# Scores and row maxima of the first two tiles moved ahead of the other tokens' transpositions, in a fused attention and expert layer on eight cores

## The chip, the cores and the metric

The kernel runs on one Trainium2 chip, on all 8 of its cores. Each core computes one of the 8 batch elements from inputs of its own and weights that are the same everywhere; the cores exchange nothing. The metric is the device time of the slowest core in microseconds.

In the text, PE is TensorE (matmuls), ACT is ScalarE, DVE is VectorE, POOL is GpSimd and SP is the queue that issues most transfers. Each engine executes its own instruction list in the written order and waits on semaphores where it needs another's result.

## The reference

Per core, x is 512 tokens by 128 channels.

```python
h = _layernorm(x) * (1 + ca) + sa
xq, xk, xv = h @ wq.T, h @ wk.T, h @ wv.T        # 512 x 1024 each
xq = xq.reshape(16, 512, 64)                      # a plain reshape: "head" g is tokens 32g..32g+31, cut into 16 chunks of 64
scores = softmax(einsum('hid,hjd->hij', xq, xk) / 8)
out = einsum('hij,hjd->hid', scores, xv).reshape(512, 1024)
x = x + ga * (out @ wo.T)
h = _layernorm(x) * (1 + cb) + sb
x = x + gb * (h + two shared experts(h) + the best two of eight routed experts(h), weighted)
```

The factors `sa, ca, ga, sb, cb, gb` come from `silu(c) @ wmod`. Because the reshape is plain, one group of 32 tokens yields a full 512 by 512 score matrix of its own, and groups do not depend on one another.

## The kernel before

**Tiles and slots.** The 512 tokens are four quads of 128, each of four groups. A group's score matrix is four tiles of 128 rows by 512, so there are 64 tiles. The attention is a software pipeline written out by hand: a loop over slots `k` (`LAST = 97` of them) stands once in each engine's list, and slot `k` works on the scores of tile `k`, the transposition of tile `k-5` and so on, and at fixed slots on the projections of the next quad. From slot 66 on, the expert units are mixed in. Nothing is scheduled by a program: the order in the code is the order on the engine.

**One tile.** `pe_score` makes two matmuls (`KH` and `KL`, the rounded part and the remainder of the keys) into one of three banks `bank_s`. DVE takes the negated row maximum (`tensor_reduce` into `nmax`), ACT the exponential with its row sum (`act_score`), DVE the reciprocal of the sum, POOL the scaling (L755), PE the transposition (`pe_turn`, L323), ACT the copy into `PT` (L505), PE the products with V (L405). Score `k` needs the exponential `k-3` to have freed its bank.

**Projections.** `pe_qk(quad, f)` multiplies for one half of K (`f` 0, 1) or Q (`f` 2, 3). ACT copies the rounded part in two pieces (`act_qk`, L482), and DVE writes the remainder in two pieces (`dve_qk`, L565). Each DVE piece waits for its ACT piece. The keys of quad 0 go another way (`pe_first_k`, `act_first_k`, `dve_first_k`), with four pieces.

**The start.** Only quad 0 is normalized, transposed and projected at first. Behind the projections of quad 0, DVE normalizes quads 1 to 3 (`normalized(q)`, L921), PE transposes them in one go (L852) and ACT writes them as `hT` (L890). The projection of quad 1 (`pe_qk(pe, 1, 0)`) needs that; it stands in slot 0. Tiles 0 and 1 read only the first half of Q (`f` 2), tiles 2 and 3 the second (`f` 3). Bank `bank_yu` holds the first half of Q's projection, `bank_o` the second, `bank_t0` the transpositions of quads 1 to 3.

**In slots 1 to 5** there is more that is done once: V of quad 0 (slots 1 and 2, PE L292, DVE L576), the matmul for the modulation in slot 3 (PE L863, ACT L901) and a small one in slot 5 (PE L866) that waits for the copy of L901, because both write `bank_yu`.

Of the kernel before, what the change touches and what calls it, by code (L numbers as in the profile page):

```python
# [100 lines left out]
def program(nc, dram):  # L101
    with ExitStack() as ctx:
# [96 lines left out]
        def wait(eng, s, count):  # L199

            if count > 0:
                eng.wait_ge(s, count)
# [93 lines left out]
        def pe_score(pe, k):  # L296
            if k < TILES:
                quad, kq = divmod(k, KQ)
                par, slot, i = quad % 2, kq // IT, k % IT
                if k == 0:  # L300
                    pe.wait_ge(part_lo, 6)
                if k == 2:
                    pe.wait_ge(part_lo, 8)
                if quad and kq == 0:
                    pe.wait_ge(part_lo, 8 * (quad + 1))
                    pe.wait_ge(k_copied, 64 * quad)
                wait(pe, exp_done, k - RING_S + 1)
                for part in (KH, KL):
                    mm = pe.matmul(bank_s[k % RING_S][:], Q[:, par, slot, i * P:(i + 1) * P], part[:, par, slot, :],  # L309
                                   start=(part is KH), stop=(part is KL))  # L310
                mm.then_inc(s_done, 1)
# [68 lines left out]
                mm.then_inc(logit_done, 1)  # L380

        def pe_slot(pe, k):
            pe_score(pe, k)
            pe_values(pe, k)
            pe_turn(pe, k)
            pe_products(pe, k)
            pe_tail(pe, k)
            pe_project(pe, k)
            pe_out(pe, k)
            for u in units_at(k):  # L390
                pe_unit(pe, u)
# [130 lines left out]
        def act_slot(act, k):  # L522
            act_out(act, k)
            act_turn(act, k)
            act_project(act, k)
            act_score(act, k)
            quad = tail_quad(k, 3)
            if quad is not None:
                act.wait_ge(u_ready, quad + 1)
                act.activation(sq[:], uq[:], ACT.Square, accum_out=ms[:]).then_inc(ms_ready, 1)  # L530
            quad = tail_quad(k, 7)
            if quad is not None:
                act.wait_ge(unT_done, quad + 1)
                act.activation(unH[:, quad * P:(quad + 1) * P], ps_u, ACT.Copy).then_inc(un_hi, 1)
            if k == TILES + 1:
                act.preload_act_table_set("gelu_and_others")
            for u in units_at(k):
                act_unit(act, u)
# [40 lines left out]
        def dve_slot(dve, link, k):  # L579
            p = out_pair(k)  # L580
            if p is not None:
                dve.wait_ge(pv_done, p + 1)
                wait(dve, y_done, p // 2)
                for odd in range(2):
                    o, sums = o_half(0, p, odd)
                    dve.tensor_copy(o, sums).then_inc(o_dve, 1)
            if k < TILES:
                r = k % RING_P
                dve.wait_ge(s_done, k + 1)
                dve.tensor_reduce(nmax[:, r:r + 1], bank_s[k % RING_S][:], AX.X, ALU.max, negate=True  # L590
                                  ).then_inc(max_done, 1)
            quad, kq = divmod(k - QK_LO, KQ)
            if 0 <= quad and quad + 1 < QUADS and kq in QK_AT:
                for odd in range(2):
                    dve_qk(dve, quad + 1, QK_AT.index(kq), odd)
            quad, kq = divmod(k - V_OUT, KQ)
            if 0 <= quad and quad + 1 < QUADS and kq in V_AT:
                for slot in range(2):
                    dve_v(dve, quad + 1, 2 * V_AT.index(kq) + slot)
            if 1 <= k <= TILES:  # L600
                r = (k - 1) % RING_P
                dve.wait_ge(exp_done, k)
                dve.reciprocal(rden[:, r:r + 1], den[:, r:r + 1]).then_inc(rden_done, 1)  # L603
            dve_tail(dve, link, k)
            for u in units_at(k):
                dve_unit(dve, u)
# [222 lines left out]
        @block.tensor  # L829
        def _(pe):  # L830
            pe.wait_ge(const_ready, 1)
            for i in range(WARM):

                pe.transpose(bank_s[0][:, 0:P], ident[:], ident[:])

            pe.wait_ge(silu_ready, 1)
            pe.wait_ge(wmod_loaded[0], 16)
            for k in range(2):
                mm = pe.matmul(ps_modT[:, k:k + 1], wmod[:, k * C:(k + 1) * C], sc[:], start=True, stop=True)
            mm.then_inc(modT_done, 1)  # L840
            pe.wait_ge(z_ready, 1)
            pe.transpose(ps_z[:, 0:P], hT[:, 0, :], ident[:]).then_inc(zT_done, 1)
            for i in range(KEEP_WARM):

                pe.transpose(bank_s[0][:, 0:P], ident[:], ident[:])
            for n in range(4):
                pe_first_k(pe, n)
            for f in range(2, 4):
                pe_qk(pe, 0, f)
            pe.wait_ge(z_ready, QUADS)  # L850
            for q in range(1, QUADS):
                mm = pe.transpose(ps_z[:, q * P:(q + 1) * P], hT[:, q, :], ident[:])  # L852
            mm.then_inc(zT_done, 1)
            for k in range(LAST):
                pe_slot(pe, k)
                if k in FIRST_V_AT:
                    for slot in range(2):
                        pe_v(pe, 0, 2 * FIRST_V_AT.index(k) + slot)
                if k == MOD_AT:

                    pe.wait_ge(wmod_loaded[1], 16)
                    pe.wait_ge(silu_ready, 2)
                    pe.matmul(ps_mod[:], scB[:], wmod[:, 2 * C:6 * C], start=True, stop=True).then_inc(mod_done, 1)  # L863
                if k == MOD_AT + MOD_STEP:
                    pe.wait_ge(mod_out, 1)
                    pe.matmul(ps_mod[:, 0:1], wmod[:, 5 * C:6 * C], sc[:], start=True, stop=True).then_inc(mod_done, 1)  # L866
            for u in LATE_UNITS:
                if u == FRONT_AT:
                    pe.wait_ge(gT_out, 1)
                    pe_back(pe, 0, (0, 1))  # L870
                if u == BACK_AT:
                    pe_back(pe, 0, (2,))
                pe_unit(pe, u)
            pe_back(pe, 0, (3,))
            pe_back(pe, 1, (0, 1, 2, 3))
# [33 lines left out]
        def _(dve):  # L909
# [30 lines left out]
            statistics(3)  # L940
            dve_first_k(dve, 2)
            dve_first_k(dve, 3)
            for q in range(1, QUADS):
                normalized(q)
            for f in range(2, 4):
                for odd in range(2):
                    dve_qk(dve, 0, f, odd)
            for k in range(LAST):
                dve_slot(dve, link, k)
                if k in FIRST_V_AT:  # L950
# [82 lines left out]
```

## Time and profile before

| what | value |
|---|---|
| median of 3 runs | 209.89 us (209.39 to 210.46) |
| the profiled execution's own time | 209.19 us |
| its span, slowest core (core 6) | 207.5 us |
| spans of the other cores | 203.3 to 206.8 us |
| granted TensorE clock, core 6 | 1.000 |
| busy share of the span: PE, ACT, DVE, POOL | 95%, 79%, 75%, 61% |

The span runs from the first to the last instruction on the slowest core; the 1.69 us between it and the execution's own time lie outside of the instructions. A time that the change adds to the span is added to the execution's own time.

### The profile page before, as it was taken

To read this page: it belongs to the slowest core of one execution; us is meant where nothing else is said; L and a number is where in the kernel's file an instruction comes from. 1 tells how busy PE (TensorE), PEld (TensorE's weight loads), DVE (VectorE), ACT (ScalarE), POOL (GpSimd) and SP (SyncE) were. 2 spreads that over 40 slices of the span, in tenths; PEclk is the share of its full clock that TensorE was granted. 3 is DMA by queue.
4 is the path that set the end of the run, shared out by engine and by line. 5 is a ranking of instruction groups with operands and counts; after the bars stand their busy time and mean duration, and the time that the engine had idled before them with its cause. 6 is when DMAs were issued, how large, how long until landed. Compare 5 with 4: busy or idle time off the path is not lost.

```text
span 207.5 us, 4457 instructions; the slowest of 8 cores (203.3 to 207.5 us)
## 1 busy us (share of the span) xinstructions
PE 197.6 (95%) x1484; PEld 158.5 (76%) x1484; DVE 156.3 (75%) x390; ACT 163.7 (79%) x398; POOL 126.7 (61%) x177
## 2 busy tenths in 40 slices
PE   6897999999999999999999999999998999999993
PEld 6795567677687687578677677877988999988792
DVE  1349899999777669887789775746898866699882
ACT  2047789989899679799678987985897999998770
POOL 1412344899998786799778997469188000689400
PEclk9999999999999999999999999999999999999999
DMA  4860059618543124433002031000000008600001
GB/s 67 282 190 0 2 96 193 120 11 194 107 99 103 32 69 103 113 94 104 0 10 91 3 77 29 3 0 3 0 0 0 5 9 219 182 0 2 3 0 52
DMA packets 14023, 13.84 MB, mean 67 GB/s; under 512 B 1576, under 2 KB 10920, under 8 KB 14000
## 3 DMA queue, kind: packets, MB, share of 16 engines
q1 hardware_dynamic: 13424, 13.35, 26.4%
q8 instruction: 12, 0.20, 0.5%
q10 hardware_dynamic: 576, 0.20, 0.4%
q14 instruction: 11, 0.09, 0.2%
HBM read 10.12 MB, written 0.28 MB: 50 GB/s over the span
## 4 chain that ended last, share of the span: by engine, by line
PE 65%; DVE 15%; DMA 9%; ACT 4%; issue 3%; SPq 2%; POOL 2%; DVEq 0%; ACTq 0%
PE bank_o L405 13%; PE bank_s L309 13%; PE bank_t L323 12%; DVE t_KL L701 6%; PE bank_s L423 5%; DMA t_PT<-gates 5%; PE bank_qkv L265 4%; PE bank_yu L360 4%; DMA t_wk<-wkT_dram 3%; PE bank_qkv L292 3%; PE bank_s L278 3%; PE bank_t L450 2%; DVE t_nmax L590 2%; SPq L821 1%; PE bank_qkv L450 1%
## 5 line engine op out<-in xcount | busy, mean ns | idle before, releaser
L755 POOL TENSOR_SCALAR t_prob<-t_prob,t_rden 128x512 f32<-128x512 f32 x64 | 45.3, 710 | 23.6 <-DVE t_rden L603 22.0
L590 DVE TENSOR_REDUCE t_nmax<-bank_s 128x1 f32<-128x512 f32 x64 | 43.8, 685 | 10.8 <-PE bank_s L309 9.7
L701 DVE TENSOR_TENSOR t_KL<-t_prob,t_KH 128x256 fp32r<-128x256 f32 (+1 forms) x68 | 39.2, 598 | 13.3 <-ACT t_KH L557 12.9
L490 ACT ACTIVATE t_prob<-bank_s,t_nmax 128x512 f32<-128x512 f32 x64 | 44.1, 690 | 6.2 <-DVE t_nmax L590 5.4
L505 ACT ACTIVATE t_PT<-bank_t 128x512 f32<-128x512 f32 x64 | 38.2, 598 | 9.3 <-PE bank_t L323 9.0
L548 ACT ACTIVATE t_prob<-bank_s,t_b 128x256 f32<-128x256 f32 (+1 forms) x68 | 34.7, 510 | 8.2 <-PE bank_s L423 7.2
L323 PEld LDWEIGHTS bank_t<-t_ident,t_prob 128*128 128x128 f32 x256 | 30.9, 140 | 10.6 <-POOL t_prob L755 2.1
L323 PE MATMUL bank_t<-t_ident,t_prob 128*128 128x128 f32 x256 | 38.6, 274 | 0.0
L309 PE MATMUL bank_s<-t_KH,t_Q 128*128 128x512 f32 x64 | 31.1, 486 | 1.3 <-DVE t_Q L565 0.9
L405 PE MATMUL bank_o<-t_PT,t_V 128*64 128x256 f32 x256 | 31.2, 385 | 0.0
L557 ACT ACTIVATE t_KH<-t_prob 128x256 fp32r<-128x256 f32 (+1 forms) x68 | 30.3, 447 | 0.0
L309 PE MATMUL bank_s<-t_KL,t_Q 128*128 128x512 f32 x64 | 25.3, 396 | 0.0
L405 PEld LDWEIGHTS bank_o<-t_PT,t_V 128*64 128x64 f32 x256 | 17.0, 136 | 9.5 <-issue 2.0
L997 POOL TENSOR_SCALAR t_PT<-t_PT,t_modT 128x512 f32<-128x512 f32 x8 | 7.1, 900 | 17.6 <-DMA t_PT<-gates 17.6
L309 PEld LDWEIGHTS bank_s<-t_KH,t_Q 128*128 128x128 f32 x64 | 12.3, 192 | 6.0 <-issue 3.1
L423 PE MATMUL bank_s<-t_unH,t_ew1H 128*128 128x256 f32 (+1 forms) x52 | 15.7, 303 | 0.0
L423 PE MATMUL bank_s<-t_unH,t_ew1L 128*128 128x256 f32 (+1 forms) x52 | 15.0, 289 | 0.0
L423 PE MATMUL bank_s<-t_unL,t_ew1H 128*128 128x256 f32 (+1 forms) x52 | 14.9, 286 | 0.0
L603 DVE RECIPROCAL t_rden<-t_den 128x1 f32<-128x1 f32 x64 | 10.0, 157 | 4.7 <-ACT t_prob L490 3.9
L490 ACT ACTIVATION_READ_ACCUMULATOR t_prob<-bank_s,t_nmax 128x1 f32 x64 | 13.1, 204 | 0.0
L309 PEld LDWEIGHTS bank_s<-t_KL,t_Q 128*128 128x128 f32 x64 | 12.2, 191 | 0.3 <-issue 0.2
L423 PEld LDWEIGHTS bank_s<-t_unH,t_ew1H 128*128 128x128 f32 x52 | 9.9, 190 | 0.1
(217 smaller groups left out, 426.8 us busy)
## 6 DMA issues: line engine op xcount, KB each, us to landing
t_raw<-w1r_dram SPq DMA_DIRECT2D x8, 256.0 KB, 2.9
t_raw<-w2r_dram SPq DMA_DIRECT2D x8, 256.0 KB, 3.8
t_PT<-gates SPq DMA_DIRECT2D x8, 256.0 KB, 6.9
t_KH<-t_KH SPq DMA_DIRECT2D x6, 256.0 KB, 3.0
t_KL<-t_KL SPq DMA_DIRECT2D x6, 256.0 KB, 4.0
t_wk<-wkT_dram SPq DMA_DIRECT2D x2, 256.0 KB, 7.3
t_wq<-wqT_dram SPq DMA_DIRECT2D x1, 512.0 KB, 9.1
t_wv<-wvT_dram SPq DMA_DIRECT2D x1, 512.0 KB, 9.8
```

Source lines behind the costliest of these rows:

```text
L309: mm = pe.matmul(bank_s[k % RING_S][:], Q[:, par, slot, i * P:(i + 1) * P], part[:, par, slot, :], start=(part is KH), stop=(part is KL))
L323: mm = pe.transpose(bank_t[kt % RING_T][:, a * P:(a + 1) * P], prob[:, kt % RING_P, a * P:(a + 1) * P], ident[:])
L405: mm = pe.matmul(bank_o[HALF[m], cols], V[:, (g // GQ) % 2, g % GQ, a, :], PT[:, g % GQ, a, cols], start=(a == 0), stop=(a == IT - 1), til ...
L423: mm = pe.matmul(bank_h[u % RING_H][:, 0:n], weights(w, e)[:, h * P:(h + 1) * P], un[:, t0:t0 + n], start=(n_pass == 0), stop=(n_pass == 2))
L490: act.activation(prob[:, r, :], bank_s[k % RING_S][:], ACT.Exp, bias=nmax[:, r:r + 1], accum_out=den[:, r:r + 1]).then_inc(exp_done, 1)
L505: act.activation(PT[:, g % GQ, :, i * P:(i + 1) * P], bank_t[kt % RING_T][:].rearrange("p (a q) -> p a q", a=IT), ACT.Copy).then_inc(t_out, 1)
L548: act.activation(g_buffer(u), bank_h[u % RING_H][:, 0:n], ACT.Gelu, bias=b1[:, b:b + 1]).then_inc(g_ready, 1)
L557: act.activation(GH[:, v % RING_G, 0:n], g_buffer(v), ACT.Copy).then_inc(g_hi, 1)
L590: dve.tensor_reduce(nmax[:, r:r + 1], bank_s[k % RING_S][:], AX.X, ALU.max, negate=True).then_inc(max_done, 1)
L603: dve.reciprocal(rden[:, r:r + 1], den[:, r:r + 1]).then_inc(rden_done, 1)
L701: dve.tensor_tensor(GL[:, v % RING_G, 0:n], g_buffer(v), GH[:, v % RING_G, 0:n], ALU.subtract).then_inc(g_lo, 1)
L755: pool.tensor_scalar(prob[:, r, :], prob[:, r, :], rden[:, r:r + 1], 1.0, ALU.mult, ALU.mult).then_inc(p_scaled, 1)
```

## The change

It moves work in three engines' lists and adds none. On PE the scores of tiles 0 and 1 stand ahead of the transpositions of quads 1 to 3, and no longer in slots 0 and 1. On DVE the remainders of Q's first half stand ahead of the normalization of quads 1 to 3, and the two pieces for the second half stand one each behind the maxima of tiles 0 and 1. On ACT the exponential of tile 0 stands ahead of the copies of quad 1's first half of K.

```diff
         def pe_slot(pe, k):
-            pe_score(pe, k)
+            if k > 1:
+                pe_score(pe, k)
             pe_values(pe, k)
...
             act_out(act, k)
             act_turn(act, k)
-            act_project(act, k)
-            act_score(act, k)
+            if k == 0:
+                act_score(act, k)
+                act_project(act, k)
+            else:
+                act_project(act, k)
+                act_score(act, k)
...
                 dve.tensor_reduce(nmax[:, r:r + 1], bank_s[k % RING_S][:], AX.X, ALU.max, negate=True
                                   ).then_inc(max_done, 1)
+            if k < 2:
+                dve_qk(dve, 0, 3, k)
...
             for f in range(2, 4):
                 pe_qk(pe, 0, f)
+            pe_score(pe, 0)
+            pe_score(pe, 1)
             pe.wait_ge(z_ready, QUADS)
...
             dve_first_k(dve, 3)
+            for odd in range(2):
+                dve_qk(dve, 0, 2, odd)
             for q in range(1, QUADS):
                 normalized(q)
-            for f in range(2, 4):
-                for odd in range(2):
-                    dve_qk(dve, 0, f, odd)
```

On PE, in its list from the transpositions of quads 1 to 3 to V of quad 0 (`bank_s` are scores, `bank_t<-t_ident,t_hT` the transpositions, `bank_qkv<-t_hT,t_wk` the projection of quad 1), the difference is:

```order
-L852 MATMUL bank_t<-t_ident,t_hT 128x128 [waits z_ready]
-L852 MATMUL bank_t<-t_ident,t_hT 128x128 x2
 L309 MATMUL bank_s<-t_KH,t_Q 128x512 [waits part_lo]
 L309 MATMUL bank_s<-t_KL,t_Q 128x512
+L309 MATMUL bank_s<-t_KH,t_Q 128x512
+L309 MATMUL bank_s<-t_KL,t_Q 128x512
+L861 MATMUL bank_t<-t_ident,t_hT 128x128 [waits z_ready]
+L861 MATMUL bank_t<-t_ident,t_hT 128x128 x2
 L265 MATMUL bank_qkv<-t_hT,t_wk 128x128 [waits h_ready]
 L265 MATMUL bank_qkv<-t_hT,t_wk 128x128 x3
-L309 MATMUL bank_s<-t_KH,t_Q 128x512
-L309 MATMUL bank_s<-t_KL,t_Q 128x512
```

The transpositions went behind both scores; the projection of quad 1 stays behind the transpositions, and score 1 went from behind the projection to ahead of it.

On DVE, from the last piece of quad 0's keys to the maximum of tile 2, before:

```order
L570 TENSOR_TENSOR t_KL<-bank_qkv,t_KH 128x4x4x32
L921 TENSOR_SCALAR t_hT<-t_x,t_mv,t_rstd 128x128 x3
L565 TENSOR_TENSOR t_Q<-bank_yu,t_Q 64x4x4x32 x2
L565 TENSOR_TENSOR t_Q<-bank_o,t_Q 64x4x4x32 x2
L590 TENSOR_REDUCE t_nmax<-bank_s 128x1 x2
L565 TENSOR_TENSOR t_KL<-bank_qkv,t_KH 64x4x4x32 x2
L603 RECIPROCAL t_rden<-t_den 128x1
L576 COPY t_V<-bank_t 128x256 x2
L590 TENSOR_REDUCE t_nmax<-bank_s 128x1
```

And after the change (its line numbers are higher by some):

```order
L575 TENSOR_TENSOR t_KL<-bank_qkv,t_KH 128x4x4x32
L570 TENSOR_TENSOR t_Q<-bank_yu,t_Q 64x4x4x32 x2
L930 TENSOR_SCALAR t_hT<-t_x,t_mv,t_rstd 128x128 x3
L595 TENSOR_REDUCE t_nmax<-bank_s 128x1
L570 TENSOR_TENSOR t_Q<-bank_o,t_Q 64x4x4x32
L595 TENSOR_REDUCE t_nmax<-bank_s 128x1
L570 TENSOR_TENSOR t_Q<-bank_o,t_Q 64x4x4x32
L570 TENSOR_TENSOR t_KL<-bank_qkv,t_KH 64x4x4x32 x2
L610 RECIPROCAL t_rden<-t_den 128x1
L581 COPY t_V<-bank_t 128x256 x2
L595 TENSOR_REDUCE t_nmax<-bank_s 128x1
```

The same instructions stand between the two ends, in another order: from `L570 ... bank_qkv` (the remainders of quad 1's first keys) on, nothing has moved.

On ACT, from the first half of Q to the exponential of tile 2 after the change; before it, the two copies `t_KH<-bank_qkv` stood ahead of all three exponentials:

```order
L483 ACTIVATE t_Q<-bank_yu 64x4x4x32 x2
L483 ACTIVATE t_Q<-bank_o 64x4x4x32 x2
L899 ACTIVATE t_hT<-bank_t,t_modT 128x128 x3
L491 ACTIVATE t_prob,t_den<-bank_s,t_nmax 128x512
L483 ACTIVATE t_KH<-bank_qkv 64x4x4x32 x2
L491 ACTIVATE t_prob,t_den<-bank_s,t_nmax 128x512 x2
```

The first exponential passed the copies of K, and the three `hT` stayed where they were.

## Rows read from the trace of the kernel before

**Rows 1.** Chain that ended last, its longest pieces in order of time (start, us, what)

```profile
16.13 0.85 DVE t_hT L921 x3
17.01 0.68 DVE t_Q L565
...
19.89 0.69 DVE t_nmax L590
...
21.30 0.59 DVE t_KL L565
...
23.47 0.61 DVE t_nmax L590
24.10 0.78 ACT t_prob L490 x2
24.88 0.54 ACT t_KH L482
...
26.06 0.78 ACT t_prob L490 x2
26.84 0.49 ACT t_mod L901
```

**Rows 2.** Timeline of PE (start, us, line, out<-in, count, [idle before <- releaser])

```profile
15.77 1.06 PE L265 MATMUL bank_o<-t_hTq,t_wq 128*128 128x128 f32 x8
17.04 0.55 PE L852 MATMUL bank_t<-t_ident,t_hT 128*128 128x128 f32 x3 [0.21 <-DVE t_hT L921]
18.48 0.50 PE L309 MATMUL bank_s<-t_KH,t_Q 128*128 128x512 f32 x1 [0.89 <-DVE t_Q L565]
18.81 0.40 PE L309 MATMUL bank_s<-t_KL,t_Q 128*128 128x512 f32 x1
19.05 1.06 PE L265 MATMUL bank_qkv<-t_hT,t_wk 128*128 128x128 f32 x8
19.86 0.48 PE L309 MATMUL bank_s<-t_KH,t_Q 128*128 128x512 f32 x1
...
20.50 1.07 PE L292 MATMUL bank_t<-t_wv,t_hT 128*32 128x256 f32 x16
...
23.73 1.05 PE L265 MATMUL bank_qkv<-t_hT,t_wk 128*128 128x128 f32 x8
...
27.38 0.38 PE L866 MATMUL bank_yu<-t_sc,t_raw 128*128 128x1 f32 x2 [0.37 <-ACT t_mod L901]
```

**Rows 3.** Timeline of ACT, 15 to 23 us

```profile
15.97 1.21 ACT L482 ACTIVATE t_Q<-bank_yu 64x512 fp32r<-64x512 f32 x2 [0.48 <-PE bank_yu L265]
...
18.43 1.15 ACT L890 ACTIVATE t_hT<-bank_t,t_modT 128x128 f32<-128x128 f32 x3
20.14 1.21 ACT L482 ACTIVATE t_KH<-bank_qkv 64x512 fp32r<-64x512 f32 x2 [0.55 <-PE bank_qkv L265]
21.37 0.69 ACT L490 ACTIVATE t_prob<-bank_s,t_nmax 128x512 f32<-128x512 f32 x1
...
22.05 0.68 ACT L490 ACTIVATE t_prob<-bank_s,t_nmax 128x512 f32<-128x512 f32 x1
```

**Rows 4.** Timeline of DVE, 17 to 24 us

```profile
21.21 1.40 DVE L565 TENSOR_TENSOR t_KL<-bank_qkv,t_KH 64x512 fp32r<-64x512 f32 x2
...
22.71 0.76 DVE L576 COPY t_V<-bank_t 128x256 f32<-128x256 f32 x2
23.38 0.68 DVE L590 TENSOR_REDUCE t_nmax<-bank_s 128x1 f32<-128x512 f32 x1
```

**Rows 5.** Busy us by stage (length, PE, PEld, DVE, ACT, POOL with counts, clock, DMA)

```profile
16.13:23.38 7.25, 6.15 (x57) 3.65 (x56) 7.01 (x15) 5.99 (x13) 1.91 (x7) 1.00 0.00 0
27.63:90.00 62.37, 62.00 (x489) 45.69 (x489) 52.70 (x129) 54.38 (x131) 50.14 (x68) 1.00 0.50 109
...
120.00:165.00 45.00, 43.63 (x351) 37.50 (x348) 32.56 (x103) 37.05 (x100) 28.24 (x36) 1.00 0.05 13
...
195.00:208.00 13.00, 8.98 (x67) 8.33 (x67) 7.06 (x16) 5.46 (x15) 0.00 (x0) 1.00 0.08 22
```

## The prediction

> **What bounds the kernel now.** I first read the chain that ended last, since the change touches only the stretch from about 16 to 23 us, and a shift there counts only if it is on that chain. It is. From 16.13 us on the chain runs through DVE alone: the normalization of quads 1 to 3, the remainders of Q, two maxima, the remainders of quad 1's first keys, two copies of V and the maximum of tile 2. From there it goes to ACT: exponential 2, the two copies of the next keys, exponential 3, and the copy of the modulation, L901 [rows 1]. PE's small matmul L866 waited 0.37 us for that copy at 27.38 [rows 2], and behind it stands all the rest of PE's list.
>
> The busy times by stage say the same. From 16.13 to 23.38 DVE is busy for 7.01 of 7.25 us, and what is missing are the hand-offs of about 0.03 us between its instructions. PE and ACT have about one microsecond of idle time each in this stretch. From 27.63 to 90 us PE is busy for 62.00 of 62.37 us [rows 5]. So two things hold: until the maximum of tile 2 DVE has no time to give away, and once L866 has run, PE's own list sets the time. The reader is to see that the whole kernel behind 27.4 us hangs on when DVE reaches one instruction, the maximum of tile 2 at 23.38 [rows 4].
>
> **The change, followed engine by engine.** It removes nothing and adds nothing, so the cost is where each engine comes to wait.
>
> DVE first. Instead of the normalization at 16.13 it now wants the first remainder of Q, and this one needs ACT's first copy. ACT copies from 15.97 on, two pieces in 1.21 us [rows 3], so the first is there at 16.58 and DVE begins at 16.61: 0.48 us that DVE had used are lost. The two pieces of about 0.69 us with a hand-off take 1.41, to 18.02. The normalization takes 0.85 [rows 1], to 18.90.
>
> PE: score 0 began 0.06 us behind the remainder it needs (17.01 plus 1.41 is 18.42, score at 18.48) [rows 1, 2]. Now it begins at 18.08, 0.40 earlier. A score takes 0.57 on PE (18.48 to 19.05), so both are through at 19.20 (I take 0.55 for the second, which has its weights already near). Only then come the three transpositions of 0.55, which before had run in the gap at 17.04, while PE waited for Q [rows 2]. They end at 19.75 instead of 17.59.
>
> ACT: before, the `hT` copies did not suffer from the wait, for ACT was busy with Q right up to 18.43, where they begin [rows 3]. Now it begins at 19.77. **This is the first loss: 1.34 us.** PE's projection of quad 1 came 0.62 behind that start (18.43 to 19.05) [rows 2, 3]; now it begins at 20.39 and its 1.06 us end at 21.45. The three copies take 1.15 and end at 20.92.
>
> Maximum 0 can run on DVE at 18.93 (its score is ready at 18.81) and ends at 19.62, so exponential 0 waits for ACT and not for it: it begins at 20.94, against 21.37 before. That is the gain of the change, 0.43 us. But it holds ACT for 0.68 (21.37 to 22.05) [rows 3], to 21.62. The copy of the keys, which could have begun at 21.48, begins at 21.62, and its first piece is there at 22.22.
>
> DVE again. Behind the normalization it runs maximum 0, a piece of Q, maximum 1, a piece of Q: four times 0.69 and a hand-off of 0.03 (a maximum takes 0.69 [rows 1]), from 18.93 to 21.81. Then it wants the first remainder of quad 1's keys, and waits until 22.25. **Before, it began it at 21.21** [rows 4]. From that start to the maximum of tile 2 there were 2.17 us (21.21 to 23.38) of DVE's own work, reciprocal and V among it, and nothing of that has moved. So maximum 2 begins at 24.42: **1.04 us later**. Of these, 0.60 is how late DVE itself comes to the keys (21.81 against 21.21: the 0.48 at 16.13, and 0.12 of hand-offs and lost overlap), and 0.44 is its wait for them.
>
> What is queued behind. Exponential 2 follows at 25.14 (24.10 before), the two key copies, exponential 3 and L901 stand behind it in ACT's list with no wait in between [rows 1]. Could something else be later still? PE's second projection of quad 1 would have to end by 25.87, when ACT wants it. PE's projection is 1.34 late, but score 1 with its 0.64 us (19.86 to 20.50) [rows 2] no longer stands behind it, so from V on PE is only 0.7 late: the projection that began at 23.73 and took 1.05 us [rows 2] begins about 24.43 and ends by 25.5. That is hidden by the 1.04. The matmul for the modulation, right behind it on PE, is covered in the same way, by exponential 3. POOL scales tile 0 later by about one microsecond, and PE's transposition of tile 0 stands so near L866 that it is hidden in PE's wait. SP's transfers of the first experts wait for L866 and move with it, as does POOL's split of them. No transfer is issued in the moved steps.
>
> So L866 runs at 28.42 instead of 27.38. Behind it I find no place where PE waits for something that has not moved too: in 62.37 us it idles for 0.37, and that idle time is ended by an exponential whose score came from PE itself. I take the full 1.04. The sum against the profiled execution is 209.19 + 1.04 = 210.2. That execution was 0.70 below the median of the runs, so the median goes from 209.89 to **210.9 us**, 0.5% slower.
>
> **Bounds.** From below: what DVE idles at 16.13 cannot be made up before maximum 2, since DVE had no gap. If the keys were in time, it would be +0.6, and if the hand-offs cost nothing, +0.48. A gain up to maximum 2 is excluded by this. From above: the trace of before has no instance of transpositions directly behind a score with ACT waiting; the nearest rows are the 0.89 and 0.21 that PE itself idled around these steps [rows 2]. Another such gap on the same path would give +1.9. What may be given back behind 27.6 is a rival below.
>
> The Trainium skill says in "TensorE: Matmul & The Clock Gate", section "Part 2: What happens when you issue a matmul", that only weight loads are pulled ahead and that matmuls stay in program order. The trace agrees: in the order of before the projection's weights were ready ahead and its matmuls began behind score 0. With a queue that let the transpositions pass the waiting scores the sum would be +0.6.
>
> **Rival 1, the keys are in time: +0.6 (210.5).** The two scores, the transpositions and ACT's copies run closer together than I laid them out. For it speaks that the margin is only the 0.44 us that DVE waits at 21.81. Against it: between the start of score 0 and the keys there is a row for each piece, and ACT's 1.15 us for `hT` and 0.68 for the exponential [rows 3] stand there in any case.
>
> **Rival 2, the PE clock falls in the longer gap: +2.6 (212.5).** PE now idles from 16.83, when Q's projections end (15.77 plus 1.06), to 18.08, 1.25 us against 0.89 at the longest before. If it came back at 1.2 GHz, the scores and transpositions (0.57, 0.55 and 0.55) would take twice as long, 1.67 more, all on the path. Against it: the granted clock is 1.00 in every stage, even from 195 to 208 us, where PE is busy for 8.98 of 13 us [rows 5]. The Trainium skill has this rule in the same page, section "Part 1: The HAM clock gate (the "warmup" mystery)": an idle array goes back to 1.2 GHz. No run here shows it yet. With this rival I count any other cause of a loss above 1.5 us.
>
> **Rival 3, faster, by a better phase: down to -0.7 (209.2) and below.** PE reaches slot 5 late by 1.04, while DVE, past its wait in slot 3 for score 4, is only 0.7 late. So DVE and ACT run nearer to PE, and the 0.37 us that PE idles before 90 us and the 1.37 us from 120 to 165 [rows 5] could shrink. Those are 1.74 together; all of it given back makes -0.7. It decides from 1.04 on. Against it: these waits are for work that PE itself started, so a relative lead is used up in the first of them. Faster by over 0.5% would need more than is there, bar a luckier start of the slowest core.
>
> **Rival 4, it does not do what it says: no change (209.9).** Exponential 0 comes 0.43 earlier, but the reciprocal that passes it on stands behind the keys' remainders on DVE, so nothing early gets through. For "no change" the losses would have to vanish as well.
>
> **Chances.** The forecast of about +1.04, between +0.7 and +1.5: 0.66. Rival 1, up to +0.7: 0.13. Rival 2 and greater losses: 0.11. Rivals 3 and 4: 0.05 each. 0.5% is 1.05 us, about what a measurement of this kernel can tell from no change, and the forecast lies upon it: I give it 0.36 above and 0.30 below. So slower is 0.36 + 0.11 = 0.47, same is 0.30 + 0.13 and rival 4's 0.05 = 0.48, faster is rival 3's 0.05. Range: from 209.7, which leaves out most of rival 3, to 211.9, which is the upper bound of +1.9 and the spread of the runs; it leaves out the fallen clock.
>
> **What would show it.** In the changed kernel on its slowest core, with its times set against those of the last K piece of quad 0 on DVE: a new wait of DVE for `t_Q` of about 0.5 us ahead of the first remainder; a wait of ACT for the transpositions of over 1 us ahead of `hT`; exponential 0 some 0.4 earlier; a wait of DVE for `t_KH` of 0.4 us; maximum 2 one microsecond late; PE's wait at the small matmul about 0.7 longer; from there all the same, and the whole span longer by one microsecond. I would be wrong if DVE does not wait for the keys, if L866 is no longer the end of PE's wait, or if the stretch from L866 to the end changes its length by over 0.3 us.

## The result and the profile after

The changed kernel took 210.75 us against 209.60 us for the kernel before, medians of 20 runs each; the ratio is **1.0068, with a 95% interval of 1.0046 to 1.0090**. It is slower: by 1.15 us between the medians, and by about 1.4 us by the ratio. The execution profiled in this comparison took 210.62 us, with a span of 208.9 us on core 0.

One run here (230.87 us, left out of the ratio) and most executions of the later runs had some cores at a lower granted clock, in the traces 0.81 from 11 to 16 us until 171 to 175 us; where nothing else is said those cores are left out, and the numbers below are of undisturbed cores, with a mean clock over 0.95.

The slowest core is another one now, and cores begin at different times, since the weights of K land at different times. So I count from one instruction that nothing of the change touches, the first matmul of Q's projection (PE, `bank_yu<-t_hTq`), and call **stretch** the time from there to the small matmul (L866 before, L875 after). Before, it was 12.61 or 12.62 us on all eight cores. After, it is 13.32 or 13.33 on seven cores (core 5 has 14.15 and comes below): **+0.72**.

The chain that ended last in the changed kernel, core 0, its pieces in order of time (start, us, what), answers to [rows 1]:

```profile
14.91 0.60 ACT t_Q L483
15.51 0.02 issue
15.53 0.65 DVE t_Q L570
16.18 0.06 issue
16.25 0.71 DVE t_Q L570
16.95 0.04 issue
17.00 1.20 PE bank_s L309 x4
18.19 0.34 PE bank_t L861 x3
18.54 0.02 issue
18.56 1.16 ACT t_hT L899 x3
19.72 0.67 ACT t_prob L491 x2
20.39 0.48 ACT t_KH L483
20.86 0.02 issue
20.89 0.68 DVE t_KL L570
```

Before, this stretch was DVE alone. Now the chain goes round all three engines: Q's copy on ACT, its remainders on DVE, both scores and the transpositions on PE, `hT`, the first exponential and the keys on ACT, and only then DVE again.

PE's timeline on the same core answers to [rows 2]:

```profile
13.71 1.16 PE L265 MATMUL bank_yu<-t_hTq,t_wq 128*128 128x128 f32 x8
...
17.00 0.50 PE L309 MATMUL bank_s<-t_KH,t_Q 128*128 128x512 f32 x1 [1.23 <-DVE t_Q L570]
...
18.03 0.49 PE L861 MATMUL bank_t<-t_ident,t_hT 128*128 128x128 f32 x3
19.07 1.16 PE L265 MATMUL bank_qkv<-t_hT,t_wk 128*128 128x128 f32 x8 [0.55 <-ACT t_hT L899]
...
27.04 0.38 PE L875 MATMUL bank_yu<-t_sc,t_raw 128*128 128x1 f32 x2 [0.37 <-ACT t_mod L910]
```

PE's gap ahead of score 0 grew from 0.89 to 1.23 us, and a new one of 0.55 stands ahead of quad 1's projection. The wait of 0.37 at the small matmul is the same as before, not longer as I had written: PE's own list and ACT's are late by the same amount.

ACT's, answering to [rows 3]:

```profile
18.56 1.16 ACT L899 ACTIVATE t_hT<-bank_t,t_modT 128x128 f32<-128x128 f32 x3 [1.21 <-PE bank_t L861]
19.61 0.69 ACT L491 ACTIVATE t_prob<-bank_s,t_nmax 128x512 f32<-128x512 f32 x1
...
20.27 1.21 ACT L483 ACTIVATE t_KH<-bank_qkv 64x512 fp32r<-64x512 f32 x2
```

And DVE's, answering to [rows 4]:

```profile
15.53 1.41 DVE L570 TENSOR_TENSOR t_Q<-bank_yu,t_Q 64x512 fp32r<-64x512 f32 x2 [0.38 <-ACT t_Q L483]
16.98 0.86 DVE L930 TENSOR_SCALAR t_hT<-t_x,t_mv,t_rstd 128x128 f32<-128x128 f32 x3
...
20.89 1.41 DVE L570 TENSOR_TENSOR t_KL<-bank_qkv,t_KH 64x512 fp32r<-64x512 f32 x2 [0.16 <-ACT t_KH L483]
...
23.07 0.68 DVE L595 TENSOR_REDUCE t_nmax<-bank_s 128x1 f32<-128x512 f32 x1
```

ACT waits 1.21 us for the transpositions, where before it had no wait, and DVE has its two new waits, for Q and for the keys. Counted from Q's projection, exponential 0 is 0.70 us earlier than before (5.90 against 6.60) and maximum 2 is 0.75 later (9.36 against 8.61).

**Nothing is given back later.** Score 63, the last, begins 114.3 us from Q's projection against 113.6, on seven of the cores, and from it to the copy of the gates both kernels take 38.6 to 38.7 us on every core.

**But 0.72 is about half of the result.** What makes up the rest is shown only in part. Two falls of PE's granted clock stand in this execution. One is late. By stage, PE alone (length, busy, granted clock, DMA share, GB/s), core 0 of the changed kernel:

```profile
150.00:170.00 20.00, 19.09 (x156) 1.00 0.01 2
175.00:190.00 15.00, 15.00 (x75) 0.85 0.32 94
190.00:204.00 14.00, 14.00 (x91) 0.96 0.01 2
```

The same stages in the slowest core of another execution of the same kernel, the third repetition below:

```profile
150.00:170.00 20.00, 19.13 (x156) 1.00 0.00 1
175.00:190.00 15.00, 15.00 (x91) 1.00 0.35 116
190.00:204.00 14.00, 13.64 (x81) 1.00 0.01 2
```

In 175 to 190 us one has 75 matmuls and the other 91. From the copy of the gates to the end took 41.3 us in the mean of the eight cores with the fallen clock, against 40.6 in the kernel before and in the third repetition. The other is early, on core 5 of the changed kernel (length, busy times of PE, PEld, DVE, ACT and POOL, clock, DMA):

```profile
12.00:15.00 3.00, 3.00 (x23) 2.67 (x20) 1.38 (x2) 1.19 (x2) 0.43 (x1) 0.50 0.50 177
15.00:18.00 3.00, 1.77 (x13) 1.53 (x13) 1.77 (x4) 2.37 (x4) 0.00 (x0) 0.95 0.00 0
```

Half of the full clock is the lower level, 1.2 GHz, over 12 to 15 us; PE had been waiting for K's weights before. This core's stretch is the one of 14.15 us. The fall begins 1.64 us ahead of Q's projection, before anything that the change touches, and core 1 of the kernel before has one too, from 7.7 to 11.1 us. Core 5 was not the slowest core, so this fall explains its stretch and not the result.

### The profile page after: what moved, and what is told of

The parts are those of the page before. It is cut to its first block, busy times and chain, and to the rows that moved or that the text cites. A ratio compares the mean times of both kernels' runs of the same rounds, so it can differ in the third digit from the quotient of the medians.

```text
span 208.9 us, 4457 instructions; the slowest of 8 cores (204.1 to 208.9 us)
## 1 busy us (share of the span) xinstructions
PE 196.9 (94%) x1484; PEld 158.8 (76%) x1484; DVE 155.6 (74%) x390; ACT 164.0 (79%) x398; POOL 127.0 (61%) x177
## 4 chain that ended last, share of the span: by engine, by line
PE 79%; DVE 8%; ACT 4%; DMA 3%; issue 2%; POOL 1%; SPq 0%; DVEq 0%; ACTq 0%
PE bank_s L309 13%; PE bank_o L406 13%; PE bank_t L323 12%; PE bank_s L424 12%; PE bank_t L451 6%; PE bank_qkv L265 4%; PE bank_yu L360 4%; DMA t_wk<-wkT_dram 3%; PE bank_qkv L292 3%; DVE t_KL L708 2%; PE bank_qkv L451 2%; PE bank_s L278 2%; PE bank_o L451 2%; PE bank_s L451 2%; ACT t_prob L491 2%
## 5 line engine op out<-in xcount | busy, mean ns | idle before, releaser
L708 DVE TENSOR_TENSOR t_KL<-t_prob,t_KH 128x256 fp32r<-128x256 f32 (+1 forms) x68 | 37.9, 572 | 15.2 <-ACT t_KH L562 14.6
L323 PE MATMUL bank_t<-t_ident,t_prob 128*128 128x128 f32 x256 | 38.7, 274 | 0.1
```

The costliest lines, as they stand in the source:

```text
L323: mm = pe.transpose(bank_t[kt % RING_T][:, a * P:(a + 1) * P], prob[:, kt % RING_P, a * P:(a + 1) * P], ident[:])
L708: dve.tensor_tensor(GL[:, v % RING_G, 0:n], g_buffer(v), GH[:, v % RING_G, 0:n], ALU.subtract).then_inc(g_lo, 1)
```

## The experiments

Each was timed against the kernel before on one chip. A single microsecond is below the scatter of the slowest core, so beside the stretch I give the mean span of the undisturbed cores over all executions, minus that of the kernel before on the same chip, with an interval from drawing executions anew.

| kernel | stretch, us | mean span against before, us |
|---|---|---|
| before | 12.61 | 0 |
| changed, four repetitions | 13.33 | +1.01 (0.70 to 1.34; 128 cores against 214) |
| transpositions between the scores | 13.24 | +0.88 (0.26 to 1.39) |
| ACT's order back | 13.41 | +0.61 (0.10 to 1.17) |
| DVE without the idle time | 12.64 | -0.18 (-0.71 to 0.42) |
| V's copies late | 12.62 | +0.09 (-0.57 to 0.86) |
| and V's first matmuls early | 11.89 | -0.56 (-1.12 to -0.03) |
| and the modulation copy first, two runs | 11.22 | -0.49 (-0.87 to -0.11) |
| changed, PE's gap filled | 13.33 | +0.41 (-0.09 to 0.94) |

**The changed kernel again.** No edit; four times, on three chips.

> The changed kernel once more, beside the kernel before on the same chip. Two parts of its loss are to be told apart. The start: from the first matmul of Q's projection to the small matmul before score 6 it took 13.33 us on seven cores against 12.61 on all eight cores before, so +0.72. The late part: in the changed kernel's trace the granted clock fell to 0.81 somewhere between 175 and 190 us on all cores. Theory S (the start is all): the stretch is again 13.33, and the fall of the clock is the chip's and not the change's, so it comes in both kernels on one chip; then the times differ by 0.7 us, 0.35%. Theory C (the change brings the fall about): it comes in the changed kernel alone, and the difference is 1.4 us, 0.7%.

> The changed kernel once more, for its time against the kernel before on one chip in undisturbed executions, and for the late fall of the granted clock. In the trace of the last look at it, cores with a full clock had none of it and took 180.1 us from the small matmul to the end, as before. Theory S (the start is all): stretch 13.33, and where the granted clock is 1.00 late, the difference of the times is 0.7 us, 0.35%. Theory C (the change brings the late fall about): a mean clock lower by 0.01 to 0.02 in the changed kernel's executions than in those of the kernel before on the same chip, and a difference near 1.4 us.

> The changed kernel against the kernel before, for their undisturbed times. From the traces so far the start makes +0.73 us, and it is still 0.73 at score 63, with nothing given back; from score 63 to the copy of the gates it is 38.65 us in both kernels; the rest varies by 1 us from core to core in both. Theory S: +0.35%, from +0.1 to +0.6%, and the mean granted clocks of both kernels are alike on this chip. Theory C (the change brings late falls of the clock): the changed kernel's are lower than those of the kernel before, and +0.7%.

The stretch was 13.32 to 13.34 on every undisturbed core each time. No trace of these had a late fall of the clock on an undisturbed core, though the program is the same. So the change does not bring the late fall by itself, which speaks against theory C. The other half of theory S, that the fall would come to both kernels on one chip, is not shown: no chip was traced with both. The three executions with no disturbed core took 210.04, 211.16 and 211.92 us, those of the kernel before 208.30 to 210.56 us (seven). By repetition the mean span was +1.33, +1.10, +0.79 and +0.82 us; together +1.01, where the stretch explains 0.72. The interval reaches down to 0.70, so the excess is not clear of noise; it led to the last two runs.

**PE's order in part.** The transpositions stand between the two scores.

```diff
             pe_score(pe, 0)
-            pe_score(pe, 1)
...
             mm.then_inc(zT_done, 1)
+            pe_score(pe, 1)
```

> The changed kernel with the transpositions of quads 1 to 3 between score 0 and score 1 on PE, instead of behind both. Theory (the keys are late for DVE because the transpositions are late): they end 0.46 us earlier, the keys are in time, and DVE's wait of 0.16 us ahead of quad 1's key remainders goes away; the stretch from Q's projection to the small matmul is 13.17 instead of 13.33, for the 0.55 us that DVE lost at the start of Q's remainders stay. Rival (the scores' order does not matter, the DVE wait is all from ACT's exponential): still 13.33. Total against the kernel before: +0.3%.

Stretch 13.24 and not the expected 13.17. The transpositions were to end 0.46 us earlier; they began 4.17 us from Q's projection instead of 4.32, and ACT's `hT` came 0.09 earlier (4.76 against 4.85). PE now waited for DVE's normalization, which ends at 4.12. PE's row, and then DVE's, on core 5 (Q's projection began at 10.44):

```profile
14.62 0.55 PE L860 MATMUL bank_t<-t_ident,t_hT 128*128 128x128 f32 x3 [0.16 <-DVE t_hT L930]
```

```profile
16.75 0.69 DVE L570 TENSOR_TENSOR t_Q<-bank_o,t_Q 64x512 fp32r<-64x512 f32 x1
17.53 1.41 DVE L570 TENSOR_TENSOR t_KL<-bank_qkv,t_KH 64x512 fp32r<-64x512 f32 x2
```

Of the wait for the keys (0.16) 0.09 are left, no more than a long hand-off. So the place of the scores on PE costs 0.09 us; most of the delay of `hT` comes from DVE's normalization, which went behind Q's remainders. This order still loses 0.63 of the 0.72, with hardly a wait of DVE left but the one for Q. PE's own list is 0.63 late as well, though: its second projection of quad 1 begins 9.59 from Q's, against 8.96 before.

**ACT's order back.** On the changed kernel, `act_project` stands ahead of `act_score` in slot 0 too.

```diff
-            if k == 0:
-                act_score(act, k)
-                act_project(act, k)
-            else:
-                act_project(act, k)
-                act_score(act, k)
+            act_project(act, k)
+            act_score(act, k)
```

> The changed kernel with ACT's order of before: quad 1's key copies ahead of exponential 0. As predicted, the exponential held the copy back by 0.14 us; in the changed kernel's trace PE's projection ended at 20.23 and ACT's copy began at 20.27. Theory (the exponential costs nothing and brings nothing): the stretch stays at 13.33 within 0.05, and the time is that of the changed kernel. Rival (the exponential ahead costs what was predicted): 13.19. Rival (it brings something by freeing tile 0 earlier): above 13.4.

Stretch 13.40 to 13.42, 0.08 longer. That is outside of the theory's 0.05, on the other side of the first rival, and at the edge of the last rival's "above 13.4". ACT on core 4 (PE's projection of quad 1 ended at 17.81), then DVE:

```profile
17.85 1.21 ACT L483 ACTIVATE t_KH<-bank_qkv 64x512 fp32r<-64x512 f32 x2 [0.55 <-PE bank_qkv L265]
19.08 0.69 ACT L491 ACTIVATE t_prob<-bank_s,t_nmax 128x512 f32<-128x512 f32 x1
```

```profile
18.47 1.41 DVE L566 TENSOR_TENSOR t_KL<-bank_qkv,t_KH 64x512 fp32r<-64x512 f32 x2 [0.17 <-ACT t_KH L483]
19.89 0.16 DVE L606 RECIPROCAL t_rden<-t_den 128x1 f32<-128x1 f32 x1
```

The key copy starts no earlier than with the exponential ahead (6.56 from Q's projection in both). The exponential had fitted wholly into ACT's wait for PE. Put back behind, it ends just when DVE wants its sum, and the reciprocal begins 1.42 us behind the keys' remainders instead of 1.33. So this part of the change is worth 0.08 us, given the rest.

**DVE without the idle time.** The kernel before, with its own order of normalization and PE's order of before, but with an earlier maximum and exponential 0.

```diff
-            for f in range(2, 4):
-                for odd in range(2):
-                    dve_qk(dve, 0, f, odd)
+            for odd in range(2):
+                dve_qk(dve, 0, 2, odd)
+            dve_qk(dve, 0, 3, 0)
...
+            if k == 0:
+                dve_qk(dve, 0, 3, 1)
...
-            act_project(act, k)
-            act_score(act, k)
+            if k == 0:
+                act_score(act, k)
+                act_project(act, k)
+            else:
+                act_project(act, k)
+                act_score(act, k)
```

> The kernel before with only the later part of DVE's order changed: normalization first, as before, then Q's first half, one piece of the second half, maximum 0, the other piece, maximum 1; exponential 0 ahead of the key copies on ACT; PE as before. It has all that gets maximum 0 and exponential 0 earlier (by one DVE piece, 0.72 us) and none of the waits that the change brought to DVE. Theory (only the idle time of DVE ahead of maximum 2 counts): the stretch from Q's projection to the small matmul is 12.61 as before and the total the same as before within 0.2%. Rival (an earlier maximum 0 is worth something): shorter by up to 0.4 us, and faster by up to 0.2%.

Stretch 12.64. ACT and DVE on core 0 (Q's projection began at 14.75):

```profile
19.95 0.69 ACT L490 ACTIVATE t_prob<-bank_s,t_nmax 128x512 f32<-128x512 f32 x1 [0.39 <-DVE t_nmax L594]
```

```profile
16.10 0.85 DVE L927 TENSOR_SCALAR t_hT<-t_x,t_mv,t_rstd 128x128 f32<-128x128 f32 x3
16.99 1.41 DVE L569 TENSOR_TENSOR t_Q<-bank_yu,t_Q 64x512 fp32r<-64x512 f32 x2
...
23.45 0.68 DVE L594 TENSOR_REDUCE t_nmax<-bank_s 128x1 f32<-128x512 f32 x1
```

Exponential 0 is 1.40 us earlier than before (5.20 against 6.60), more than the change itself gets, and maximum 2 comes at 8.70, 0.09 later than before. An early exponential 0 is worth nothing here, and where DVE has no idle time and `hT` is not late, there is next to no loss (0.03). What this run does not separate is DVE's idle time from PE's late projection; both are absent.

**V's copies late.** The kernel before, with DVE's four copies of V in slots 3 and 4 (`FIRST_V_OUT`) instead of 1 and 2.

```diff
-                if k in FIRST_V_AT:
+                if k in FIRST_V_OUT:
                     for slot in range(2):
-                        dve_v(dve, 0, 2 * FIRST_V_AT.index(k) + slot)
+                        dve_v(dve, 0, 2 * FIRST_V_OUT.index(k) + slot)
```

> The kernel before with DVE's four copies of V of quad 0 two slots later (slots 3 and 4 instead of 1 and 2). Maximum 2 comes 0.67 us earlier on DVE. Theory D (DVE up to maximum 2 is what bounds the start, as the chain has it): the stretch from Q's projection to the small matmul is 11.94 instead of 12.61. Theory P (PE stands right behind DVE: in the kernel before its second projection of quad 1 ended at 24.78 and ACT copied from it at 24.83, 0.05 later): nothing is gained, 12.6. I expect P; then DVE's idle time costs, but taking work from DVE does not pay alone.

Stretch 12.62, theory P. ACT on core 0:

```profile
20.30 0.69 ACT L491 ACTIVATE t_prob<-bank_s,t_nmax 128x512 f32<-128x512 f32 x1 [0.62 <-DVE t_nmax L591]
...
21.69 1.21 ACT L483 ACTIVATE t_KH<-bank_qkv 64x512 fp32r<-64x512 f32 x2 [0.61 <-PE bank_qkv L266]
```

Exponential 2 came earlier by the 0.67, and then ACT waited 0.61 for PE's second projection. Its copy began 10.05 to 10.07 us from Q's projection, where it had begun at 10.05 or 10.06. So although the chain of before named DVE alone, PE was level with it: the 0.03 to 0.05 us between the end of PE's projection and the copy are a hand-off, just as long here, where ACT stood waiting. A gain on DVE alone is worth nothing here.

The late copies also have a price behind the stretch. At score 11 PE waited 0.78 us for an exponential (0.37 before), and this score began 20.46 us from Q's projection against 20.04:

```profile
32.09 0.50 PE L310 MATMUL bank_s<-t_KH,t_Q 128*128 128x512 f32 x1 [0.78 <-ACT t_prob L491]
```

At score 63 this kernel was 0.1 to 0.4 us late.

**V's first matmuls early.** In addition, PE makes the first half of V in its gaps ahead of the transpositions.

```diff
             for f in range(2, 4):
                 pe_qk(pe, 0, f)
+            for slot in range(2):
+                pe_v(pe, 0, slot)
...
-                if k in FIRST_V_AT:
+                if k == FIRST_V_AT[1]:
                     for slot in range(2):
-                        pe_v(pe, 0, 2 * FIRST_V_AT.index(k) + slot)
+                        pe_v(pe, 0, 2 + slot)
```

> The kernel of the run before in the list, and in addition the first eight matmuls of V of quad 0 (1.0 us) ahead of the transpositions on PE, where PE idled 0.21 and 0.89 us. Theory: PE's list is 1.0 us shorter behind score 0, DVE's 0.7 shorter up to maximum 2, so the modulation copy comes 0.68 earlier and the stretch is 11.9 instead of 12.61: 0.3% faster than before. Rival (V's weights land too late, at about 15 to 16 us, and PE waits for them): 12.6 or longer on cores that start early.

Stretch 11.89, as worked out. Of the 0.72, score 11 and all behind it up to score 63 keep 0.53 to 0.62. PE waited 0.56 us at score 11, so part of the gain goes into the wait that V's late copies had already shown.

**The modulation copy first.** In addition, ACT copies the modulation ahead of exponential 3.

```diff
             act_project(act, k)
+            if k == MOD_AT:
+                act.wait_ge(mod_done, 1)
+                act.activation(mod[:].rearrange("p k c -> p (k c)"), ps_mod[:], ACT.Copy).then_inc(mod_out, 1)
             act_score(act, k)
```

> The kernel of the run before in the list, and ACT's copy of the modulation ahead of exponential 3. In the kernel before PE waited 0.37 us for that copy, which stood behind exponential 3 for 0.68 us. Theory: score 6 begins another 0.3 us earlier, the stretch to the small matmul becomes 11.2 to 11.5, and the kernel is 0.45% faster than before. Rival (exponential 3 is late now and score 6 waits for it): the small matmul is earlier, but score 6 is not; 0.3% as without it.

> The kernel with V's first matmuls early, its copies late and the modulation copied ahead of exponential 3, for its time. In its trace score 6 came 0.97 us earlier than in the kernel before, but at score 11 only 0.53 was left (a wait of 0.76 us for an exponential, against 0.37 before), and 0.56 to score 63. Theory: 0.27% faster than before (-0.56 us), from -0.5 to 0%. Rival (the gates' transfers at the end take it up): no difference.

Stretch 11.22, and score 6 comes 0.97 earlier than before. PE on core 2:

```profile
17.64 0.55 PE L858 MATMUL bank_t<-t_ident,t_hT 128*128 128x128 f32 x3
18.36 0.50 PE L310 MATMUL bank_s<-t_KH,t_Q 128*128 128x512 f32 x1 [0.17 <-DVE t_Q L569]
...
26.55 0.50 PE L310 MATMUL bank_s<-t_KH,t_Q 128*128 128x512 f32 x1 [0.29 <-ACT t_prob L491]
...
34.15 0.50 PE L310 MATMUL bank_s<-t_KH,t_Q 128*128 128x512 f32 x1 [0.76 <-ACT t_prob L491]
```

At score 11 (34.15) PE waits 0.76 us for an exponential where it had waited 0.37, and from there 0.53 to 0.57 of the gain is left, no more than without this edit. The mean span is 0.49 us below that of the kernel before, over two runs (-0.23 and -0.73), with zero outside of the interval. The first of them had been expected to be 0.45% faster, and was 0.1%. The two executions with no disturbed core took 209.25 and 208.76 us, against 209.62 to 210.00 of before on the same chips. So this version and the one with V early are both faster than before by about 0.2%, and these runs do not tell the two apart.

**The clock at the start.** In the four control runs I counted the undisturbed core executions whose mean granted clock was 0.9885 or less.

> The changed kernel once more, for the granted clock of single cores. So far, in undisturbed cores, a mean granted clock of 0.9885 or less was seen in 12 of 98 core executions of the changed kernel, in 10 of 76 of its two variants with PE's gap of 1.23 us ahead of score 0, in 2 of 156 of the kernel before and in 4 of 178 of the variants without the longer gap; these cores took about 2.2 us more. Theory G (the longer gap at the start now and then costs a stretch of low clock): again about one core in eight, and a trace that catches one has a granted clock of 0.5 somewhere between 12 and 25 us and a stretch from Q's projection to the small matmul of over 14 us instead of 13.33. Rival (chance): 1 in 80 as in the kernel before.

> The changed kernel with nine transpositions of the identity into a free bank ahead of score 0 on PE, about 1 us of work in the gap of 1.23 us. It changes nothing of what the other engines wait for. Theory G: low clocks of 0.9885 or less come in at most 1 in 50 undisturbed core executions, the stretch to the small matmul stays at 13.33, and the mean span of undisturbed cores is 0.7 us over that of the kernel before and not 1.07. Rival: one in eight as in the changed kernel, the gap has nothing to do with it.

```diff
+            pe.wait_ge(part_lo, 1)
+            for i in range(9):
+                pe.transpose(bank_s[0][:, 0:P], ident[:], ident[:])
             pe_score(pe, 0)
             pe_score(pe, 1)
```

The repetition had 4 of 30, which makes 16 of 128 in all for the changed kernel; the kernel before had 2 more of 58, which makes 4 of 214. With the gap filled it was 0 of 28, and the stretch stayed at 13.33. At one in eight, 0 of 28 would come by chance in 2 to 3 of 100 cases. The mean span was +0.41 us, with an interval that holds both 0.7 and zero. So the counts speak for the gap, but weakly. The threshold was chosen after the first repetitions, and counted at 0.9925 it is 34 of 128 against 46 of 214, 27% and 21%. Cores of one execution are not independent either: three of the 16 came in one.

The theory also wanted a trace that shows where the clock falls. In the 38 undisturbed cores that were traced of the kernels with the longer gap none shows it behind Q's projection; where a clock was low it was low in the wait for K's weights. But the cores at 0.81, which the counts leave out, do show it. PE of core 3 and then of core 6, in one execution of the fourth repetition (length, busy time of PE, clock, DMA; then the timeline's row of quad 1's projection):

```profile
13.80:16.30 2.50, 1.90 (x8) 0.81 0.00 0
16.40:19.40 3.00, 3.00 (x24) 0.50 0.00 0
16.13 1.94 PE L265 MATMUL bank_qkv<-t_hT,t_wk 128*128 128x128 f32 x8 [0.55 <-ACT t_hT L899]
```

```profile
18.00:21.00 3.00, 3.00 (x30) 0.81 0.00 0
17.75 1.35 PE L265 MATMUL bank_qkv<-t_hT,t_wk 128*128 128x128 f32 x8 [0.55 <-ACT t_hT L899]
```

On core 3 PE had waited 1.06 us ahead of score 0 and 0.55 ahead of the projection, and then the clock went to 0.50, which is 1.2 GHz, for the rest of the projection and for V. The stretch was 15.71 us, against 14.45 on core 6. Such a fall, beginning 5.3 to 5.8 us behind the start of Q's projection, stands in 5 of the 18 traced cores at 0.81 of the kernels with the longer gap ahead of score 0 (there 1.05 to 1.23 us), and in none of the 14 of the others (0.82 us at most). By chance alone that would come in about 4 of 100 cases, if cores count as independent. It cost 1.1 to 1.3 us of the stretch. So theory G has its trace, at a core clock of 0.81; for cores at full clock it rests on the counts.

## Why the prediction was right, and where it was not

**The side and the size held.** Forecast was 210.9 us, +1.04; measured were +1.4 us in the first comparison and +1.0 in the mean of cores on other chips. But the sum came near these partly by luck: of +1.04 for the stretch only 0.72 was there. The remainder, 0.3 us in the mean of cores, is not clear of noise, and in the first comparison it is bound up with a fall of the clock that stood in no term.

**DVE's first wait (0.48): right.** The remainders of Q begin 1.82 us from Q's projection (13.71 to 15.53) where the normalization had begun at 1.36 (14.77 to 16.13): 0.46.

**The transpositions behind both scores: the delay right in kind and too large, its cause half right.** I had ACT start `hT` 1.34 us later; it was 1.19 (4.85 against 3.66 from Q's projection). The two scores took 1.03 us and not 1.12, the transpositions began at once behind them, and the exponential began 1.05 us behind `hT`'s start and not 1.17, since back-to-back instructions of ACT overlap as DVE's do. And with the transpositions between the scores `hT` came only 0.09 earlier, since the normalization ended at 4.12: the scores had hidden a delay of DVE that is nearly as long.

**The step that failed in size: DVE's wait for quad 1's keys.** I wrote 0.44 us; it was 0.16. It is the end of the chain of small overestimates above. With 0.09 of that wait left the loss was 0.63 (transpositions between the scores), where rival 1 had 0.60 with none; the changed kernel lies between rival 1 and the forecast, nearer to rival 1.

**"It holds ACT": wrong, and the gain larger than written.** Exponential 0 came 0.70 us earlier and not 0.43, and it brought no more for that. I charged exponential 0 with holding the key copy back by 0.14 us. The copy began 0.04 behind the end of PE's projection, with and without it, and the exponential ahead is worth 0.08. The statement of rival 4 that nothing early gets through, since the reciprocal stands behind the keys, holds only as long as the exponential's sum is there before the keys' remainders end; with ACT's order back it was not (reciprocal 1.42 us behind their start instead of 1.33).

**"PE's wait at the small matmul about 0.7 longer": wrong**, 0.37 in both. It did not even follow from my sum, in which PE's list was 0.7 late and ACT's 1.04. PE's second projection began 9.68 us from Q's against 8.96, so 0.72 late as I had it, and maximum 2 was 0.75 late. I had called PE hidden where it was level with DVE and ACT, before and after. So the loss reaches L866 on two ways of one length, through DVE's list and through the late `hT` and PE's. Both start on DVE, one with its wait for Q and one with the normalization that now stands behind Q's remainders, and no run takes away one alone.

**Nothing given back behind L866: right.** The 0.73 is there at score 63 and 38.65 us follow in both.

**Rival 2, the clock.** I gave it 2.6 us and 0.11; by its own terms (1.04 and 1.67) the sum is 2.7. As a fall in every execution it did not come: in all 38 undisturbed traced cores with the longer gap the granted clock was 1.00 from score 0 to the small matmul. In cores at 0.81 it came in 5 of 18, not in the scores and transpositions as I had it but behind them, in quad 1's projection and V, and it cost 1.1 to 1.3 us and not 1.67. At full clock it may come in some executions, and since the slowest of eight cores counts, this would matter more for the metric than for a mean. The Trainium skill ("TensorE: Matmul & The Clock Gate", section "Part 1: The HAM clock gate (the "warmup" mystery)") ties the lower clock to idle time of the array. The trace agrees in that each of the five falls in the stretch comes behind the longer wait of PE; but 13 cores with the same wait had none, so the wait alone does not decide it.

**The late fall to 0.81** was in no step. In the profiled execution it came with 0.7 us more behind the copy of the gates (41.3 against 40.6); how much of the first comparison's 1.4 is due to it is not shown, as of the other executions, and of the kernel before on that chip, there is no trace with it. There the cores of all 19 undisturbed executions had mean clocks of 0.970 to 0.994, while on the three later chips undisturbed cores of both kernels were mostly at 0.99 to 1.00 (0.984 to 1.000). The Trainium skill, in the same page under "Seeing it yourself", states that a whole die is brought to 13/16 of the clock once three of its cores run dense matmuls; 0.81 is that number, and here cores 0 to 3 were at it for 15.1 us each and cores 4 to 7 for 7.9. In the traces of later runs it differs: there two cores next to each other (0 and 1, 2 and 3, 4 and 5, or 6 and 7) were at 0.81 for some 160 us, while the other two of their die stayed at full clock, though all ran the same matmuls; and in four traces, that of the kernel before among them, no core was at it. It lies between the two levels of 1.2 and 2.4 GHz. Whether the change has a part in it, and what tips a chip into it, stays open.

## What to carry to other kernels

Before moving work ahead, ask for every engine on the chain whether it will have to wait at the new place: an engine that is busy throughout turns each new wait into time, and a result that comes earlier on an engine beside it is worth nothing. The chain names one engine; look at how far the next one stands behind it (here PE was level) before expecting a gain from relieving the first. Work that waits for nothing (here V's matmuls) belongs into the gaps of the engine that bounds the rest. And follow a gain past the place where it was made: of 0.72 us at the small matmul 0.54 were left five scores later.

## What the runs showed of the hardware

- The stretch of about 13 us repeats within 0.04 us on nearly all undisturbed cores in the traces of one kernel, over several chips, while the slowest core's total scatters by over 2 us. A change of 0.1 us could be read in it.
- The start of Q's projection lay between 10.4 and 15.8 us, by when K's weights landed. In 12 of the 14 traces the slowest undisturbed core was the one that began last.
- Consecutive instructions of ACT overlap by some 0.1 us if the second is waiting ready (1.16 us for the three `hT`, the next beginning 1.05 behind their start). Where it waits for another engine it begins some 0.04 us behind that engine's end instead (20.27 behind 20.23 for quad 1's keys).
- The granted clock of a pair of neighbouring cores fell to 0.81 in the later traces, 0.2 to 3.5 us behind the start of Q's projection, and stayed there to 171 to 175 us; both cores of a pair were at it for equally long. On such cores a further fall to 0.50 came in the stretch in 5 of 18 with the longer wait of PE and in 0 of 14 without.
